# Layer 0 of a four-layer residual kernel as f16 products of split operands, its second half between units of layer 1

## The diff under test

- Layer 0 takes f16 parts of `x` and of the block-diagonal matrices, three products for each of the former fp32 matmuls. ScalarE writes the high part of `x` (`x0_high`), VectorE the low part (`x0_low`).
- VectorE builds the matrices in three batches (`w0_diag_of`): identity added, split in two, each part spread and masked.
- On TensorE, groups 0 to 3 stand ahead of layer 1, groups 4 and 5 after its second unit, 6 and 7 after its third. VectorE and ScalarE follow that order.
- The transposes of `zcat` and `b1` come ahead of layer 0.
- `W1` and `x` are loaded ahead of `slot`, and VectorE's addition of the identity to `W1` is one instruction, ahead of the slot indices and the first exponential.
- Units of PSUM are given to other banks (not shown).

```diff
@@ -114,7 +115,8 @@
...
         w0_blocks = sb("w0_blocks", [P, NG0, NH])
-        w0_diag = sb("w0_diag", [P, NG0, P])
+        w0_half = sb("w0_half", [P, 2, NG0, NH], F16)
+        gated_h = sb("gated_h", [P, NT, P])
         gh16 = sb("gh16", [P, 2, NT, P], F16)
@@ -158,6 +160,10 @@
...
         k16 = toep_flat[0:LA, K0:K0 + NH * LB].bitcast(F16).rearrange("a (h c b) -> a h c b", h=NH, c=2)
+        K0 += NH * LB
+        x16 = toep_flat[:, K0:K0 + NG0 * T].bitcast(F16).rearrange("p (c g k n) -> p c g k n", c=2, g=NG0, k=KC)
+        K0 += NG0 * T
+        w0_diag = toep_flat[:, K0:K0 + NG0 * P].bitcast(F16).rearrange("p (c g n) -> p c g n", c=2, g=NG0)
@@ -357,15 +363,12 @@
...
             sp.dma_start(cond_bc[:, :], bass.AP(cond.tensor, 0, [[0, P], [1, NB]])).then_inc(cond_in, 16)
+            sp.dma_start(w1_nat[:, :, :], W1.rearrange("(k p) i -> p k i", p=P)).then_inc(w1_in, 16)
+            for g in range(NG0 // 2):
+                sp.dma_start(x_sb[:, g, :], x[g * G0:(g + 1) * G0].rearrange("b c t -> (b c) t")).then_inc(x_in[g], 16)
             sp.dma_start(slot_bc[:, :], bass.AP(slot.tensor, 0, [[0, P], [1, NB]])).then_inc(slot_in, 16)
-            def load_x(g):
+            for g in range(NG0 // 2, NG0):
                 sp.dma_start(x_sb[:, g, :], x[g * G0:(g + 1) * G0].rearrange("b c t -> (b c) t")).then_inc(x_in[g], 16)
-            sp.dma_start(w1_nat[:, :, :], W1.rearrange("(k p) i -> p k i", p=P)).then_inc(w1_in, 16)
-            for g in range(2):
-                load_x(g)
@@ -376,8 +379,6 @@
...
                                      la_in[(b0 + i) // GA], 16)
-                    if b0 + i + 2 < NG0:
-                        load_x(b0 + i + 2)
             for k in range(KC):
@@ -511,16 +512,32 @@
...
-            for k in range(KC):
+            def w1t_high(k):
                 await_unit(act, ("w1t", k))
...
+            def x0_high(g):
+                act.wait_ge(x_in[g], 16)
+                nc.scalar.activation(x16[:, 0, g], x_sb[:, g, :].rearrange("p (n k) -> p k n", k=KC),
+                                     ACT.Copy).then_inc(x0_hi, 1)
...
-            for g in range(NG0):
+            x0_high(0)
+            x0_high(1)
+            w1t_high(0)
+            x0_high(2)
+            w1t_high(1)
+            x0_high(3)
+            w1t_high(2)
+            w1t_high(3)
+            for g in range(NG0 // 2):
+                x1_high(g)
+                x0_high(NG0 // 2 + g)
+            for g in range(NG0 // 2, NG0):
                 x1_high(g)
@@ -676,7 +693,12 @@
...
             V.memset(lora_h16[:, :, :, :], 0.0).then_inc(lora_zeroed, 1)
-            V.memset(w0_diag[:, :, :], 0.0).then_inc(w0_zeroed, 1)
+            def w1_eye():
+                dve.wait_ge(w1_in, 16)
+                d = bass.AP(arena, 0, [[arena.shape[1], P], [T + P, KC], [1, P]])
+                V.tensor_tensor(d, d, ident[:, :].unsqueeze(1).to_broadcast([P, KC, P]), ALU.add).then_inc(eye_added1, KC)
@@ -687,6 +709,9 @@
...
                                    ALU.mult, ALU.add).then_inc(w0_index_ready, 1)
+            dve.wait_ge(consts, 3)
+            link(V.reduce_sum(eye_rows[:, :], ident[:, :].rearrange("p (q d) -> p d q", q=G0), axis=mybir.AxisListType.X))
+            w1_eye()
             dve.wait_ge(slot_in, 16)
@@ -696,22 +721,25 @@
...
-            def w0_blocks_of(g0, g1):
+            def w0_diag_of(g0, g1):
...
                     dve.wait_ge(w0_in[g], 16)
-                for b in range(G0):
-                    own = slice(b * NH, (b + 1) * NH)
-                    ins = V.tensor_tensor(w0_diag[own, g0:g1, own], w0_blocks[own, g0:g1, :],
-                                          ident[own, own].unsqueeze(1).to_broadcast([NH, g1 - g0, NH]), ALU.add)
-                ins.then_inc(w0_ready, g1 - g0)
-            def w1_eye():
-                dve.wait_ge(w1_in, 16)
-                for k in range(KC):
-                    d = w1_nat[:, k, k * P:(k + 1) * P]
-                    V.tensor_tensor(d, d, ident[:, :], ALU.add).then_inc(eye_added1, 1)
+                G, n = slice(g0, g1), g1 - g0
+                link(V.tensor_tensor(w0_blocks[:, G, :], w0_blocks[:, G, :],
+                                     eye_rows[:, :].unsqueeze(1).to_broadcast([P, n, NH]), ALU.add))
+                link(V.tensor_copy(w0_half[:, 0, G], w0_blocks[:, G, :]))
+                link(V.tensor_tensor(w0_half[:, 1, G], w0_blocks[:, G, :], w0_half[:, 0, G], ALU.subtract))
+                for c in range(2):
+                    ins = V.tensor_tensor(w0_diag[:, c, G, :].rearrange("p g (q d) -> p g q d", q=G0),
+                                          w0_half[:, c, G, :].unsqueeze(2).to_broadcast([P, n, G0, NH]),
+                                          w0_mask[:, :].unsqueeze(1).unsqueeze(3).to_broadcast([P, n, G0, NH]), ALU.mult)
+                ins.then_inc(w0_ready, n)
+            def x0_low(g):
+                dve.wait_ge(x0_hi, g + 1)
+                V.tensor_tensor(x16[:, 1, g], x_sb[:, g, :].rearrange("p (n k) -> p k n", k=KC), x16[:, 0, g],
+                                ALU.subtract).then_inc(x0_ready, 1)
@@ -724,19 +752,12 @@
...
+            x0_low(0)
             dve.wait_ge(s4_in, 16 * 2)
...
             rate, dt = small[:, 2, 0:N], small[:, 2, N:N + 1]
-            dve.wait_ge(consts, 3)
-            dve.wait_ge(w0_zeroed, 1)
-            w1_eye()
-            w0_blocks_of(0, 1)
-            w0_blocks_of(1, 2)
-            w1t_low(0)
-            w0_blocks_of(2, 4)
-            w1t_low(1)
             dve.wait_ge(ai_in, 16)
@@ -745,20 +766,28 @@
...
                 V.tensor_copy(zcat[:, 1, half, :], dim).then_inc(z_ready, 1)
-            w0_blocks_of(4, 6)
-            x1_low(0)
-            w1t_low(2)
-            x1_low(1)
-            w0_blocks_of(6, 8)
-            x1_low(2)
-            x1_low(3)
-            w1t_low(3)
+            w0_diag_of(0, 2)
             await_unit(dve, ("z", 0))
...
             V.tensor_copy(zt[:, 0:2, :].rearrange("p a h -> p (a h)"), ps(("z", 0))[:, 0:2 * NH]).then_inc(free_of(("z", 0)), 1)
-            for g in range(4, NG0):
+            x0_low(1)
+            w1t_low(0)
+            x0_low(2)
+            w1t_low(1)
+            w0_diag_of(2, 4)
+            x0_low(3)
+            w1t_low(2)
+            x1_low(0)
+            w1t_low(3)
+            for g in range(1, NG0 // 2):
                 x1_low(g)
+            w0_diag_of(NG0 // 2, NG0)
+            for g in range(NG0 // 2, NG0):
+                x0_low(g)
+            for g in range(NG0 // 2, NG0):
+                x1_low(g)
@@ -972,21 +1001,6 @@
...
-            for g in range(NG0):
-                pe.wait_ge(w0_ready, g + 1)
-                pe.wait_ge(x_in[g], 16)
-                claim(pe, ("l0", g))
-                for k in range(KC):
-                    last = mm(ps(("l0", g))[:, k * P:(k + 1) * P], x_sb[:, g, k:T:KC], w0_diag[:, g, :],
-                              start=True, stop=True)
-                last.then_inc(full_of(("l0", g)), 1)
-                if g == NG0 - 3:
-                    pe.wait_ge(z_ready, 4)
-                    pe.wait_ge(b1_in, 16)
-                    claim(pe, ("z", 0))
-                    nc.tensor.transpose(ps(("z", 0))[:, 2 * NH:2 * NH + KC], b1_nat, ident[0:KC, 0:KC])
-                    transposes(("z", 0), [zcat[:, i].rearrange("h c n -> h (c n)") for i in range(2)], NH, NH)
             def product(dst, pairs, first=True, final=True):
@@ -1020,10 +1034,32 @@
...
+            def layer0(g):
+                pe.wait_ge(w0_ready, g + 1)
+                pe.wait_ge(x0_ready, g + 1)
+                claim(pe, ("l0", g))
+                for k in range(KC):
+                    last = product(ps(("l0", g))[:, k * P:(k + 1) * P],
+                                   [(lambda a: x16[:, a, g, k, :], lambda b: w0_diag[:, b, g, :])])
+                last.then_inc(full_of(("l0", g)), 1)
+            pe.wait_ge(z_ready, 4)
+            pe.wait_ge(b1_in, 16)
+            claim(pe, ("z", 0))
+            nc.tensor.transpose(ps(("z", 0))[:, 2 * NH:2 * NH + KC], b1_nat, ident[0:KC, 0:KC])
+            transposes(("z", 0), [zcat[:, i].rearrange("h c n -> h (c n)") for i in range(2)], NH, NH)
+            for g in range(NG0 // 2):
+                layer0(g)
             for g in range(NG0 // 2):
                 await_read(pe, ("l0", g))
-            for m in range(KC):
-                l1_main(m, 0)
+            l1_main(0, 0)
+            l1_main(1, 0)
+            layer0(4)
+            layer0(5)
+            l1_main(2, 0)
+            layer0(6)
+            layer0(7)
+            l1_main(3, 0)
             for g in range(NG0 // 2, NG0):
```

More of the change, by code:

```diff
@@ L101, in cond_resid_kernel @@
         cond_own = sb("cond_own", [P, NG0, G0])
+        eye_rows = sb("eye_rows", [P, NH])
         slot_own = sb("slot_own", [P, NGA, GA])
-        cond_sum = sb("cond_sum", [P, NG0])
         slot_sum = sb("slot_sum", [P, NGA])
         lane = sb("lane", [P, 1], I32)
```

(43 more changed lines are left out.)

## What the kernel has to compute

```python
x = x + einsum('bct,bcd->bdt', x, L0_weights[cond])          # layer 0: a 32x32 matrix per batch entry
x = x + (einsum('bti,oi->bto', x, W1) + b1 + 2 * lora(x))    # layer 1: 512x512 and a rank-16 adapter per entry
x = x + (base(x) + 2 * gated_experts(x))                     # layer 2: 512x512, top-2 gates over 8 low-rank experts
x = x + (fft_conv(x * mask, K) + x * mask * D) * mask        # layer 3: K from exp, sin and cos of the parameters
```

## Baseline

| what | value |
|---|---|
| median of 3 runs (lowest, highest) | 141.68 us (140.99, 142.94) |
| span of the profiled execution | 140.2 us |
| busy: PE, DVE, ACT, POOL | 111.5, 87.4, 53.3, 53.0 us |
| chain that ended last: PE, DVE, DMA | 52%, 33%, 4% of the span |

### Its profile

One profiled execution on the slowest core, in us unless ns is written; L12 is line 12 of the kernel. 1 busy time (PEld: TensorE's weight loads), 2 busy tenths in 40 slices (PEclk: granted clock), 3 DMA queues, 4 the chain that ended last, 5 costly groups with the idle time before them and its releaser, 6 DMA issues.

```text
span 140.2 us, 2874 instructions
## 1 busy us (share of the span) xinstructions
PE 111.5 (80%) x1099; PEld 74.2 (53%) x1099; DVE 87.4 (62%) x230; ACT 53.3 (38%) x90; POOL 53.0 (38%) x63
## 2 busy tenths in 40 slices
PE   3927999999999800998775999999999999997000
PEld 1307999974448300784445957545645556666000
DVE  5389974449999987999999688811133052546100
ACT  0304433169999204596744730123313313340000
POOL 4477860498059950188140150000030230357000
PEclk9997799999999995599999999999999999999755
DMA  0499796239800000000000014999999822122221
GB/s 7 146 372 327 210 226 177 52 71 343 92 0 5 0 0 0 0 0 2 0 0 5 7 16 106 307 357 351 348 348 348 279 105 49 47 67 88 72 90 59
DMA packets 22922, 17.79 MB, mean 127 GB/s; under 512 B 10944, under 2 KB 19572, under 8 KB 22908
## 3 DMA queue, kind: packets, MB, share of 16 engines
q1 hardware_dynamic: 22100, 16.37, 38.7%
q0 software_dynamic: 608, 1.20, 3.2%
q10 hardware_dynamic: 200, 0.04, 0.1%
HBM read 15.42 MB, written 2.18 MB: 126 GB/s over the span
## 4 chain that ended last, share of the span: by engine, by line
PE 52%; DVE 33%; DMA 4%; issue 3%; ACT 1%; SPq 0%; DVEq 0%
PE bank L996 23%; PE bank L980 11%; PE bank L1131 10%; PE bank L960 7%; DMA slot_bc<-in_itok_B_dram 4%; DVE w2t L664 4%; DVE toep L673 3%; DVE toep L771 2%; PE bank L1076 1%; DVE lora_h L805 1%; DVE w2t L660 1%; DVE w2t L661 1%; DVE w2t L662 1%; DVE w2t L829 1%; DVE w2t L823 1%
## 5 line engine op out<-in xcount | busy, mean ns | idle before, releaser
L501 POOL TENSOR_TENSOR arena<-x_sb 128x512 f32<-128x512 f32 (+1 forms) x8 | 9.6, 1206 | 37.9 <-DVE x_sb L932 37.9
L996 PE MATMUL bank<-w2t,x2t 128*128 128x512 f16 x96 | 22.0, 379 | 0.0
L996 PE MATMUL bank<-xt,w1t 128*128 128x512 f16 x96 | 21.4, 379 | 0.0
L923 DVE TENSOR_TENSOR xt<-bank,xt 128x512 f16<-128x512 f32 x8 | 5.5, 692 | 19.8 <-ACT xt L632 19.8
L980 PE MATMUL bank<-w_diag,x_sb 128*128 128x128 f32 x64 | 15.3, 400 | 0.0
L980 PEld LDWEIGHTS bank<-w_diag,x_sb 128*128 128x128 f32 x64 | 15.1, 330 | 0.0
L996 PEld LDWEIGHTS bank<-xt,w1t 128*128 128x128 f16 x96 | 9.4, 99 | 10.5
L1131 PE MATMUL bank<-toep,xt 128*32 128x256 f16 (+3 forms) x408 | 14.3, 292 | 0.0
L996 PEld LDWEIGHTS bank<-w2t,x2t 128*128 128x128 f16 x96 | 9.2, 98 | 9.6
L996 PE MATMUL bank<-lora_h,lb 128*128 128x256 f16 x48 | 7.7, 329 | 7.5 <-DVE lora_h L805 7.5
L628 ACT ACTIVATE x_sb<-bank 128x512 f32<-128x512 f32 x8 | 4.8, 597 | 21.9 <-PE bank L996 21.9
(11 more groups left out here) (175 smaller groups left out, 189.7 us busy)
## 6 DMA issues: line engine op xcount, KB each, us to landing
toep<-conv_kernels SPq DMA_DIRECT2D x8, 1024.0 KB, 12.0
arena<-in_L_cond_W_dram SPq DMA_DIRECT2D x2, 1024.0 KB, 6.4
x_sb<-in_x_dram SPq DMA_DIRECT2D x8, 256.0 KB, 3.9
out_dram<-arena SPq DMA_DIRECT2D x7, 256.0 KB
arena<-in_L_cond_lora_As_dram SPq DMA_DIRECT2D x32, 32.0 KB, 2.0
x_sb<-in_L_cond_A_dram SPq DMA_DIRECT2D x1, 256.0 KB
x_sb<-in_L_cond_B_dram SPq DMA_DIRECT2D x4, 64.0 KB, 5.2
out_dram<-arena SPq DMA_DIRECT2D x2, 128.0 KB
```

The source lines that it names most:

```text
L501: nc.gpsimd.tensor_tensor(out_sb[:, t % 4, c], conv_out[:, t % 2, c], x_sb[:, t, c], ALU.add).then_inc(out_ready, 1)
L923: V.tensor_tensor(xt16[:, 1, :, t * P:(t + 1) * P], ps(("x3t", t))[:, :].rearrange("p (k n) -> p k n", k=KC), xt16[:, 0, :, t * P:(t + 1) ...
L996: last = mm(dst, lhs(a), rhs(b), start=first and i == 0, stop=final and i == n - 1)
```

## Measured

The edit cost 11.1% of the run time.

The kernel after took 156.82 us (median of 4 runs, 156.27 to 157.73) against 141.86 us (median of 4) of the kernel before on the same chip: a ratio of 1.111, 95% interval 1.104 to 1.118. It is 15 us slower. The span of the profiled execution is 155.2 us against 140.2.

A forecast was written before the change was run, and what follows sets the result against it. VectorE's list was to bound the kernel, starting at 40 instead of 31.3 us, almost 9 us late; less 1 to 1.5 us from the decay tables, this gave 149 us, slower by 7.3 us, range 144 to 153 us.

The forecast's parts named there:

- the path that it gave for the kernel after: VectorE's low parts and builds, layer 1 near 28 us, group 7 at 39 us, VectorE's list at 40 us.
- Groups 4 to 7 behind three units of layer 1: TensorE: group 7 waits behind 36 matmuls, 7.9 us, and 3 us of its half of layer 0.
- the estimate of 0.75 a group: TensorE's layer 0 in f16: 0.75 us a group, 6 us in all, instead of about 15 us.
- The list was to shift along as a whole: VectorE's list starts at 40 instead of 31.3 us, almost 9 us late, and the rest shifts along.
- three builds of the matrices: VectorE: three builds of five instructions replace the old blocks, about even; one, 1.5 us, stands ahead of layer 1.
- 0.69 us for a low part of x: VectorE: eight subtractions priced at 0.69 us from the same shape, 5.5 us more.
- 1 to 1.5 us from tables that no longer overlap the list's start: GpSimd's decay tables come earlier and no longer overlap the start of VectorE's list, giving back 1 to 1.5 us.
- not the scarce engine: TensorE in layer 0: the change shortens its work from about 15 to 6 us, but it was not scarce.
- The order on TensorE: Experiments' rival: the list starts late because group 7 waits behind three units of layer 1, 8 us; no chance given.
- The slot load behind W1 and x: Ahead of the z copies at 18.5 us, VectorE waits for the slots, now loaded behind 2 MB; wait not sized.
- A low clock of TensorE as the main cause: Experiments' rival: TensorE's low granted clock between 6 and 32 us makes layer 1 late; no chance given.
- The prediction's way to a faster kernel: About a dozen slow list instructions speed up, up to 10 us back, near 140 us; faster by over 2%: 0.11.

The follow-up runs named there:

- the three other edits: Against the kernel after: tables wait for the last low part of x, layer 0 whole ahead of layer 1, slot load first; 149.02 us, ratio 1.059 to before.

## Afterwards

### Why the prediction missed

The prediction said slower, by 7.3 us to 149 us, with 153 us as the upper end. The kernel became slower by 15 us. The direction was right, and so was the path that it gave for the kernel after; the size was half.

**The main cause, as measured.** The change shortens a path on TensorE and makes a longer one on VectorE. The rest of the kernel waits for VectorE's list for the convolution kernel, and that list starts at 45.42 instead of 31.19 us. Before, the way to its start led through TensorE's fp32 layer 0 (15.0 us of the chain that ended last, up to 29.9 us), while VectorE was idle for 11.4 us. After, it leads through VectorE, which is busy for 33.0 instead of 19.8 us ahead of the list. Eight low parts of x are 8.3 us of that, four of them (3.9 us) in the chain itself and four beside units of layer 1; 5.7 us are a tiny addition that waited beside two GpSimd instructions. When GpSimd was held back until the low parts were written, the addition fell from 5.87 to 0.20 us and the kernel from 156.8 to 151.2 us. When the low parts of x were left out, beside that hold, a whole layer 0 ahead of layer 1 and an earlier slot load, the kernel fell from 149.0 to 142.1 us, the time of the kernel before within 1%; 5.0 of these 6.9 us were an earlier start of the list. In eight kernels the list started anywhere between 31.2 and 46.7 us, and the span less that start was always 108.7 to 110.2 us.

**What held.** VectorE's copies of the transposed `zcat` and `b1` were put at 18.5 us and ran at 18.1. Groups 4 to 7 behind three units of layer 1 were put at 10.9 us in all, and took 10.6 (33.54 to 44.14 us). Two groups at a granted clock of 1.00 took 1.50 us, the estimate of 0.75 a group; groups 0 to 3, at 0.50, took 1.37 each, so layer 0 took 8.5 and not 6 us, but the chain ran on VectorE meanwhile. The list was to shift along as a whole, and did: from its first instruction to the low part of layer 2's weights it took 43.1 us before and 43.0 after.

**The step that failed: three builds of the matrices, put "about even" with the old blocks, and the one ahead of layer 1 at 1.5 us.** The first build took 1.5 us, from 16.69 to 18.18. The second took 7.2 us, from 21.45 to 28.61, as its first addition, which reads both operands from SBUF, came to stand beside GpSimd's decay tables: it took 5.87 us, and 0.20 us when the tables were held back. The prediction had seen that the tables would start earlier and counted it as a gain; it did not ask what VectorE would be doing at that moment. Before, the tables ran from 26.5 to 32.0 us, and up to 31.2 us VectorE idled for TensorE or ran instructions with an operand in PSUM, such as layer 0's low part (L723), which kept its 0.69 us. So layer 1 started at 33.54 us and not near 28, and the list was 5.4 us later than foretold. With the two points below on the list and behind it, 1 to 1.5 and 0.8 us, that is 7.2 to 7.7 of the 7.8 us by which the forecast was short.

The Trainium skill, page "SBUF — State Buffer", section "Who interferes with whom", says that a VectorE instruction with two SBUF inputs contends with a GpSimd instruction that reads SBUF, and that the loser blocks in full. The trace agrees: 5.87 us under the tables, 0.20 us without; the subtraction with a PSUM input kept its 0.69 us beside the same tables. By the records the addition starts 0.28 us ahead of the first table, and alone it would have been done by then; GpSimd's times in the profile are rough, and no run here shows which of the two came first. Two SBUF operands are not needed for such a loss: in the kernel with the tables held back, layer 0 whole ahead of layer 1 and the slot load first, the list's first instruction, with one 32x64 operand, in SBUF, took 1.99 instead of 0.17 us beside the second table.

**A term that was too small: 0.69 us for a low part of x, 5.5 us in all.** They took 1.06 us each, 8.3 us in all. The price was read from a subtraction of the same shape whose source was PSUM read along its rows, whereas these read fp32 from SBUF in steps of four elements. Read in steps of one, they took 0.68 us and ScalarE's high parts 0.63 instead of 1.12 us; the kernel with the three other edits went from 149.0 to 144.9 us. The Trainium skill, page "Advanced Engine Details and Errata", section "SBUF Cachelines", says that SBUF has lines of 16 bytes and that an access to a new line each time is penalized; a step of four fp32 elements is just that, and 1.06 against 0.68 us agrees. In the sum for the kernel after, this error was hidden by luck: three low parts stood ahead of layer 1 at 0.98 instead of 0.69 us on the path, while the eight other instructions there, put at 0.69 us too, came to 4.6 instead of 5.5 us.

**A gain that did not come: 1 to 1.5 us from tables that no longer overlap the list's start.** The list's first two instructions did fall from 0.81 to 0.17 and from 1.08 to 0.18 us, but the two behind them rose from 0.46 to 1.42 us together, and the next from 0.18 to 0.58, beside GpSimd's next instruction, the low part of the adapters, which moved along with the list. The list took 43 us either way.

**Not foreseen: about 0.8 us behind the list.** TensorE's transposes and small matmuls right after it took 1.65 and 2.96 us, at granted clocks of 0.62 and 0.64, against 1.09 and 1.97 at 1.00. That is 1.5 us; the last stretch, behind VectorE's last addition, was 0.75 us shorter than before, for which no run shows the cause.

**Said of the kernel before, and wrong.** The prediction called TensorE "not the scarce engine" for layer 0. From 31.3 us on that holds, but ahead of it the path ran through TensorE: its layer 0 and the transposes before it are over 18 us of the chain between 11.4 and 29.9 us. What less work there is worth without VectorE's new work no run shows in full: without the low parts of x the kernel came back to the time of before, and not below it.

**The rivals.** The order on TensorE was worth 3.9 us (152.9 us with layer 0 whole ahead of layer 1), the idle time that VectorE spends on it, not the 8 us of the three units. The slot load behind W1 and x, which the prediction named as a wait, cost nothing that could be had back: with it first, the kernel took 158.1 us, as VectorE then waited for W1 instead. A low clock of TensorE as the main cause does not fit: with the tables held back layer 0's first four groups still ran at a granted clock of 0.50, and the kernel was 5.6 us faster; without the low parts of x layer 0 ran at 0.50 to 0.84 and took 9.8 us in all, and the kernel was as fast as before. The prediction's way to a faster kernel, slow instructions in the list that come back to their short time, did not happen: the one at 1.13 us took 1.12 us in the kernel after, again beside GpSimd's low parts of the adapters, which moved along with the list.

### What to carry to other kernels

Before work is moved from one engine to another, ask how much idle time the other engine has ahead of the point for which the rest waits. Here TensorE's layer 0 stood on the path and fell from 15 to 8.5 us, but VectorE, which had been idle for 11.4 us ahead of its list, was busy for 13.3 us more, and the path went over to it. When a producer comes earlier, look at what its consumer on GpSimd will now run beside, since a VectorE instruction of 0.2 us that reads SBUF can cost the length of GpSimd's whole stretch (5.87 us here). A price for an instruction is to be taken from a row with the same source memory and the same step, not only the same shape.

### What the runs showed of the hardware that was not expected

- One VectorE addition of 128x64 elements lasted through two GpSimd instructions one after the other, 5.87 us; it did not get in between them at 24.5 us. The wait shows inside the recorded time of the addition, not as idle time ahead of it.
- The same 24 f16 products of 128x128x128 took 2.74 us where the granted clock was 0.50 (1.2 GHz), 1.72 us where it was 0.84 and 1.50 us where it was 1.00 (2.4 GHz). In the kernel after, TensorE had idled for 7.7 us ahead of the second slow stretch; with GpSimd's tables held back it had idled for only 2.0 us ahead of the same stretch, which was as slow. Two units of layer 1 behind such a stretch took 5.34, 6.77 and 8.03 us, at granted clocks of 1.00, 0.78 and 0.65, in the kernel after, with the slot load first and with the tables held back; the 8.03 us are of the longest of that kernel's four executions.
- TensorE's weight loads in steps of four f16 elements cost nothing that shows at a granted clock of 0.50: 24 products took 2.75 us with them and 2.74 without.
